# Pieces moved between the two score pairs of a step, key blocks shifted by 32 columns, and fewer filler matmuls

## The diff under test

Each step now runs: first score pair, pieces, filler (if any), second score pair, values. The pieces come from one generator, `pieces(b, s)`, from which the order of the ring is made as well. The transposes of q and k are two pieces in steps 10 and 11; the transposes of hn stand behind the values of step 0. Batches 0 to 2 have no filler and batch 3 has eleven; the two fillers of each gate piece and one at the start are gone. The key columns of `wqk` are rotated by 32, so that an operand piece reads q from one group of 32 rows and k from the next, with its four matmuls interleaved. ScalarE's copies for pieces stand between the two tanhs of a step, and VectorE's and GpSimd's lists are reordered.

```diff
-    GATE_STEP, TURN_STEP, OPERAND_STEPS, SUMS_STEP = 8, 9, (12, 13, 14, 15), 5
-    HEAT_SUMS = 2
-    PROJ_STEPS = (0, 2, 2, 1)
-    H2T_STEPS = (0, 6, 6, 3)
-    LOGIT_STEPS = (0, 8, 8, 5)
-    RANK_STEPS = (0, 14, 11, 7)
-    TURN_W_STEPS = (0, 13, 11, 8)
-    HEAT_STEPS = (5, 6, 7, 8, 9, 10, 11, 12, 14)
-    HEAT_LAST = (1, 2, 3, 4, 5, 6, 7, 8, 9, 10, 11, 12, 13, 14, 15)
-    FIRST_STEPS = (1, 4, 5)
+    H_STEP, QKV_STEPS, SUMS_STEPS = 0, (2, 3, 4, 5), (8, 6, 6, 6)
+    GATE_STEP, TURN_STEPS, OPERAND_STEPS = 8, (10, 11), (12, 13, 14, 15)
+    FIRST_STEPS = (1, 6, 9)
+    PROJ_STEP = 1
+    H2T_STEPS = (0, 7, 7, 5)
+    LOGIT_STEPS = (0, 9, 9, 7)
+    RANK_STEPS = (0, 15, 13, 9)
+    TURN_W_STEPS = (0, 12, 12, 8)
+    HEAT_STEPS = ((), (), (), (2, 3, 4, 6, 8, 10, 11, 12, 13, 14, 15))
+    KSHIFT = 32
...
             def prep_operand(b, i):
-                rows = slice(32 * i, 32 * i + 32)
                 pe.wait_ge(*freed("kT", b))
-                for name, a in (("q", 0), ("k", 1)):
-                    r = claim(name, b, i)
-                    mm(r[:], spread[rows, 2 * a], qkT_hi[rows, a], start=True, stop=False)
-                    mm(r[:], spread[rows, 2 * a + 1], qkT_lo[rows, a], start=False, stop=True
-                       ).then_inc(ring_full, 1)
+                q, k = claim("q", b, i), claim("k", b, i)
+                qrows = slice(32 * i, 32 * i + 32)
+                krows = slice(32 * ((i + 1) % QUADS), 32 * ((i + 1) % QUADS) + 32)
+                mm(q[:], spread[qrows, 0], qkT_hi[qrows, 0], start=True, stop=False)
+                mm(k[:], spread[krows, 2], qkT_hi[krows, 1], start=True, stop=False)
+                mm(q[:], spread[qrows, 1], qkT_lo[qrows, 0], start=False, stop=True).then_inc(ring_full, 1)
+                mm(k[:], spread[krows, 3], qkT_lo[krows, 1], start=False, stop=True).then_inc(ring_full, 1)
...
                 for s in range(STEPS):
-                    scores(b, s)
+                    scores(b, s, 0)
+                    for name, *key in pieces(b, s):
+                        piece(name, *key)
+                    if s in HEAT_STEPS[b]:
+                        mm(AV[:], zeros[:], warm[:], start=False, stop=False)
+                    scores(b, s, 1)
                     if b == s == 0:
                         heat(AV[:], HEAT_START[3])
                     if s > 0:
                         values(b, s - 1)
-                        if s in (HEAT_STEPS if more else HEAT_LAST):
-                            mm(AV[:], zeros[:], warm[:], start=False, stop=False)
                     elif b > 0:
                         values(b - 1, STEPS - 1)
...
+                    if s == H_STEP and b + 1 < B:
+                        prep_hn(b + 1)
```

More of the change, by code:

```diff
@@ L58, in adaln_block @@
     STEPS = QUADS * TT
-    GATE_STEP, TURN_STEP, OPERAND_STEPS, SUMS_STEP = 8, 9, (12, 13, 14, 15), 5
+    H_STEP, QKV_STEPS, SUMS_STEPS = 0, (2, 3, 4, 5), (8, 6, 6, 6)
+    GATE_STEP, TURN_STEPS, OPERAND_STEPS = 8, (10, 11), (12, 13, 14, 15)
+    FIRST_STEPS = (1, 6, 9)
     HEAT_START = (6, 20, 8, 4)
-    HEAT_SUMS = 2
-    PROJ_STEPS = (0, 2, 2, 1)
-    H2T_STEPS = (0, 6, 6, 3)
-    LOGIT_STEPS = (0, 8, 8, 5)
-    RANK_STEPS = (0, 14, 11, 7)
-    TURN_W_STEPS = (0, 13, 11, 8)
-    HEAT_STEPS = (5, 6, 7, 8, 9, 10, 11, 12, 14)
-    HEAT_LAST = (1, 2, 3, 4, 5, 6, 7, 8, 9, 10, 11, 12, 13, 14, 15)
+    PROJ_STEP = 1
[4 more added lines that the diff above has]
+    HEAT_STEPS = ((), (), (), (2, 3, 4, 6, 8, 10, 11, 12, 13, 14, 15))
     LAST_CENTER, LAST_NORM, LAST_TURN, LAST_LOGIT, LAST_RANK = 0, 1, 2, 3, 5
-    FIRST_STEPS = (1, 4, 5)
     MODS_FIRST = 4
     NG = 2 * HEADS
+    KSHIFT = 32
+    KHEADS = KSHIFT // HD
     PROJ = 3 * D + NG
@@ L343, in adaln_block, with pieces @@
         operand_uses(0, 0)
+        def pieces(b, s):
+            more = b + 1 < B
+            if more and s == H_STEP:
+                yield "h", b + 1
+            if b >= 1 and s == PROJ_STEP:
+                yield "wo", b - 1
+            if more and s in QKV_STEPS:
+                yield "qkv", b + 1, QKV_STEPS.index(s)
+            if b == 0 and s in FIRST_STEPS:
+                yield "operand", b, 1 + FIRST_STEPS.index(s)
+            if s == SUMS_STEPS[b]:
+                yield "gate", b
+            if b >= 1 and s == H2T_STEPS[b]:
+                yield "h2T", b - 1
+            if b >= 1 and s == LOGIT_STEPS[b]:
+                yield "logit", b - 1
+            if more and s in TURN_STEPS:
+                yield "turn", b + 1, TURN_STEPS.index(s)
+            if b >= 1 and s == RANK_STEPS[b]:
+                yield "rank", b - 1
+            if more and s in OPERAND_STEPS:
+                yield "operand", b + 1, OPERAND_STEPS.index(s)
@@ L344, in adaln_block @@
         for b in range(B):
-            more = b + 1 < B
             for s in range(STEPS):
[L347 to L371, removed]
@@ L372, in adaln_block @@
+                for name, *key in pieces(b, s):
+                    if name == "operand":
+                        operand_uses(*key)
+                    elif name == "turn":
+                        use(("qT", "kT")[key[1]], key[0])
+                    else:
+                        use(name, *key)
+                    if name == "gate":
+                        use("csum", b)
+                    if name == "h":
+                        use("hn", b + 1)
         use("wo", B - 1)
@@ L385, in _ @@
             sp.dma_start(wqk[:, 0:D], w_q).then_inc(s_wqkv, 16)
-            sp.dma_start(wqk[:, D:2 * D], w_k).then_inc(s_wqkv, 16)
+            sp.dma_start(wqk[:, D + KSHIFT:2 * D], w_k[:, 0:D - KSHIFT]).then_inc(s_wqkv, 16)
+            sp.dma_start(wqk[:, D:D + KSHIFT], w_k[:, D - KSHIFT:D]).then_inc(s_wqkv, 16)
             sp.dma_start(wv[:], w_v).then_inc(s_wqkv, 16)
@@ L477, in _ @@
                    allow_small_or_imprecise_dtypes=True).then_inc(consts_ready, 1)
-            pool.wait_ge(s_wqkv, 48)
+            pool.wait_ge(s_wqkv, 64)
             g.tensor_copy(wvp.rearrange("p (j i d) -> p i j d", j=LANES, i=QUADS),
@@ L576, in _ @@
             unit_qk(1)
-            norm(2, 0)
             pool.wait_ge(mod_ready, 1)
@@ L583, in _ @@
             gated(1)
+            norm(2, 0)
             norm(2, 1)
@@ L587, in _ @@
             weights(3)
-            weights(4)
             norm2(0)
             squares(2, 0)
+            weights(4)
             squares(2, 1)
+            weights(5)
             second_rows(0)
-            weights(5)
             unit_qk(2)
-            norm(3, 0)
             weights(6)
             gated(2)
+            norm(3, 0)
             norm(3, 1)
+            residual(1)
             weights(7)
-            residual(1)
             store_rows(0, (0,))
-            weights(8)
             norm2(1)
             squares(3, 0)
+            weights(8)
             squares(3, 1)
+            weights(9)
             second_rows(1)
-            weights(9)
             unit_qk(3)
@@ L667, in full, with turned_qk @@
                 return R[:, ring_bank(*key)]
[L669 to L678, removed]
+            def turned_qk(b, a):
+                r = full(("qT", "kT")[a], b)
+                if b >= 1:
+                    act.wait_ge(ring_full, USE[("k", b - 1, QUADS - 1)] + 1)
+                if b == 0:
+                    act.wait_ge(spread_ready, 1)
+                nc.scalar.activation(qkT_hi[:, a], r[:], ACT.Copy).then_inc(hi_ready, 1)
             def operand(b, i):
@@ L709, in _ @@
             gates(0)
-            turned_qk(0)
+            turned_qk(0, 0)
+            turned_qk(0, 1)
             operand(0, 0)
@@ L722, in _ @@
                                      scale=SHARPNESS).then_inc(tanh_ready, 1)
-                    if b == 0 and s in FIRST_STEPS:
-                        operand(0, 1 + FIRST_STEPS.index(s))
+                        if pr == 0 and b == 0 and s in FIRST_STEPS:
+                            operand(0, 1 + FIRST_STEPS.index(s))
+                        if pr == 0 and more and s in TURN_STEPS:
+                            turned_qk(b + 1, TURN_STEPS.index(s))
+                        if pr == 0 and more and s in OPERAND_STEPS[:3]:
+                            operand(b + 1, OPERAND_STEPS.index(s))
+                    if more and s == OPERAND_STEPS[3]:
+                        operand(b + 1, 3)
                     if s == GATE_STEP and more:
                         gates(b + 1)
[L727 to L730, removed]
                     if b >= 1 and s == TURN_W_STEPS[b]:
@@ L785, in gate_columns @@
             def gate_columns():
-                dve.wait_ge(s_wqkv, 48)
+                dve.wait_ge(s_wqkv, 64)
                 dve.wait_ge(s_gates, 32)
@@ L936, in prep_gates @@
                 v.tensor_scalar(gate[:, :, 0:HEADS], gt[:, :, 0:HEADS], 0.375, 0.625, ALU.mult, ALU.add)
-                v.tensor_scalar(gate[:, :, HEADS:NG], gt[:, :, HEADS:NG], 0.1875, 0.3125, ALU.mult, ALU.add
```

(142 more changed lines are left out.)

## The computation

```python
B, T, D, HEADS, HD = 4, 512, 128, 16, 8
h = layernorm(x) * (1 + ca) + sa                  # mod = silu(c) @ wmod gives sa, ca, ga, sb, cb, gb
q, k = l2_normalize(layernorm(h, gamma, beta) @ w_q), l2_normalize(... @ w_k)
v = h @ w_v
resonance = 0.5 + 0.5 * tanh((q @ k.T - 0.27) * 15.0)            # per head, 512 x 512
gate_q, gate_k = 0.25 + 0.75 * sigmoid(q . g_q), 0.25 + 0.75 * sigmoid(k . g_k)
x = x + ga * (((resonance * gate_q * gate_k) @ v) @ w_o + b_o)
h = layernorm(x) * (1 + cb) + sb
x = x + gb * moe(h)      # 8 experts of 344 hidden columns, the top 2 of each row, softmax of their logits
```

## Where the time went without the edit

| what | value |
| --- | --- |
| time of the profiled execution / its span | 304.49 us / 302.4 us |
| attention, first tanh to the last tanh's start | 31.8 to 192.8 us |
| windows of 42.2, 40.5, 40.2 and 39.1 us (batches 0 to 3): PE busy | 39.84, 39.52, 39.15, 35.15 us |
| the same: ACT busy | 35.23, 33.90, 33.52, 31.30 us |
| granted TensorE clock in each of them | 1.00 |
| ACT idle before a tanh (L721), released by scores (L1353) | 23.9 us in 32 waits |
| filler matmuls in attention: AV<-warm,zeros / R<-warm | 42 / 8 |
| last row store of batch 2 issued, first gather issued, first transpose of a gathered tile | 188.81, 192.20, 194.88 us |

### Profiler output for the unedited kernel

One profiled execution on the slowest core, in us unless ns is written; L12 is line 12 of the kernel. 1 busy time (PEld: TensorE's weight loads), 2 busy tenths in 40 slices (PEclk: granted clock), 3 DMA queues, 4 the chain that ended last, 5 costly groups with the idle time before them and its releaser, 6 DMA issues.

```text
span 302.4 us, 6181 instructions
## 1 busy us (share of the span) xinstructions
PE 263.9 (87%) x1788; PEld 161.8 (54%) x1803; DVE 199.1 (66%) x666; ACT 187.7 (62%) x309; POOL 137.3 (45%) x179
## 2 busy tenths in 40 slices
PE   2789799999999999999998999889999999999600
PEld 1364444334544344544333422378899999999500
DVE  7879766975589896886836355197764545545246
ACT  2262587999678998688995689633444554554200
POOL 6210923581154436349774117523677554454500
PEclk9999999999999999999999999999999999999955
DMA  5300063011101001001111001122233332200083
GB/s 120 108 1 0 2 165 96 0 48 50 41 7 47 24 6 57 25 23 34 37 54 57 24 7 50 46 65 72 73 108 94 93 84 66 60 30 37 35 285 140
DMA packets 19928, 17.93 MB, mean 59 GB/s; under 512 B 4233, under 2 KB 16585, under 8 KB 19897
## 3 DMA queue, kind: packets, MB, share of 16 engines
q1 hardware_dynamic: 15656, 11.75, 14.1%
q0 software_dynamic: 2272, 4.72, 4.4%
q10 hardware_dynamic: 1968, 1.07, 1.2%
HBM read 10.75 MB, written 6.78 MB: 58 GB/s over the span
## 4 chain that ended last, share of the span: by engine, by line
PE 62%; DVE 19%; ACT 7%; issue 7%; DMA 2%; POOL 0%; POOLq 0%; DVEq 0%; ACTq 0%
PE AV L1366 13%; PE S L1353 8%; PE R L1504 7%; ACT tanh L721 5%; PE AV L1491 3%; PE R L1336 3%; PE S L1472 3%; PE R L1315 3%; PE R L1301 3%; PE S L1477 2%; PE S L1473 2%; PE S L1474 2%; PE S L1476 2%; PE S L1475 2%; PE R L1491 2%
## 5 line engine op out<-in xcount | busy, mean ns | idle before, releaser
L721 ACT ACTIVATE tanh<-S 128x1024 f32<-128x1024 f32 x128 | 123.4, 1027 | 24.5 <-PE S L1353 23.9
L1366 PE MATMUL AV<-tanh,gvz 128*32 128x512 f32 x512 | 68.4, 605 | 0.3 <-issue 0.3
L1353 PE MATMUL S<-QA,KA 32*128 32x512 f32 x256 | 51.7, 489 | 4.2 <-ACT tanh L721 3.0
L632 POOL DMA_INDIRECT yrows<-proj,qkT x39 | 37.5, 960 | 34.8 <-DVE proj L1273 31.6
L748 ACT ACTIVATE sg<-S 128x344 f32<-128x344 f32 x39 | 17.9, 458 | 42.4 <-PE S L1477 42.4
L1264 DVE SCALAR_TENSOR_TENSOR hid<-sg,qkT,S 128x344 f32<-128x344 f32 x39 | 22.3, 572 | 30.0 <-ACT sg L748 29.7
L558 POOL DMA_INDIRECT xrows<-h2x,addr x32 | 31.3, 980 | 23.0 <-DVE h2x L1028 13.8
L1504 PE MATMUL R<-wd,hidT 128*128 (+1 forms) x234 | 32.6, 275 | 0.0
L1353 PEld LDWEIGHTS S<-QA,KA 32*128 32x128 f32 x256 | 21.6, 181 | 18.3 <-ACT tanh L721 11.8
L485 POOL TENSOR_TENSOR rstd<-ve,mhalf 128x4 f32<-128x4 f32 x12 | 12.5, 1045 | 41.2 <-DVE ve L820 41.1
L1504 PEld LDWEIGHTS R<-wd,hidT 128*128 128x128 f32 (+1 forms) x234 | 29.2, 191 | 0.2 <-issue 0.2
(11 more groups left out here) (200 smaller groups left out, 541.7 us busy)
## 6 DMA issues: line engine op xcount, KB each, us to landing
qkT<-xrows SPq DMA_DIRECT2D x39, 66.0 KB, 1.9
wraw<-in_L_ffn_Wg SPq DMA_DIRECT2D x8, 172.0 KB, 2.4
wraw<-in_L_ffn_Wu SPq DMA_DIRECT2D x8, 172.0 KB, 2.2
xin<-in_L_attn_x SPq DMA_DIRECT2D x4, 256.0 KB, 3.2
wd<-in_L_ffn_Wd SPq DMA_DIRECT2D x8, 128.0 KB
room<-yrows SPq DMA_DIRECT2D x4, 256.0 KB, 4.4
gvz<-yrows ACTq DMA_DIRECT2D x4, 256.0 KB, 5.1
out_x<-xin SPq DMA_DIRECT2D x4, 256.0 KB, 2.0
```

What stands on the lines that cost most here:

```text
L632: pool.indirect_dma_start(yrows, bass.IndirectOffsetOnAxis(ap=xg.bitcast(I32)[:, j % XRING, D:D + 1], axis=0), yv[:, j % YRING], None).the ...
L721: a.activation(tanh[:, n % 4], S[:, pr], ACT.Tanh, bias=-THRESHOLD * SHARPNESS, scale=SHARPNESS).then_inc(tanh_ready, 1)
L1353: last = mm(S[:, pr, u], KA[r0:r0 + 32, i, kt * P:(kt + 1) * P], QA[r0:r0 + 32, i, :], start=True, stop=True)
L1366: last = mm(AV[32 * lane:32 * lane + 32, :], gvz[:, kt, i, lane], tanh[:, n % 4, lane % 2], start=s == 0, stop=s == STEPS - 1)
```

## On the chip

The kernel now needs 1.2% more time.

The changed kernel takes 310.02 us (median of four runs, 308.41 to 318.19) against 306.36 us of the kernel before. The ratio is 1.012, with a 95% interval of 1.0073 to 1.0168: a little slower, within 2%. The run of 318.19 us had a clearly lower granted clock (0.924, the others 0.955 to 0.963), and the ratio is taken without it. The profiled execution took 308.41 us, with a span of 306.3 us against 302.4 us.

A forecast was written before the change was run, and what follows sets the result against it. TensorE and ScalarE were taken to hold each other in attention. Savings of 7 (fillers), 7 (operand pieces) and 4 us (filled gaps), less 8 (split pairs) and 2 us (end), gave 8 us less: 298 us, range 290 to 305.

The forecast's parts named there:

- the two savings of 7 us each: In attention: removing fillers was to save 7 us, and overlapping matmul pairs in 16 operand pieces another 7 us.
- removes 11.6 us; I count 7 us: Removed TensorE fillers: 31 of 0.32 us and 8 of about 0.22 us, counted as 7 us saved.
- operand pieces, "7 us": With q and k on different row groups, matmul pairs overlap, saving about 0.46 us in each of 16 pieces.
- a step with little work for TensorE is ScalarE's: Attention steps: two tanhs take about 1.95 us, so a step without a piece is ScalarE's, one with a piece TensorE's.
- 4 us more: Pieces between score pairs fill the wait for a tanh and let TensorE lag without starving ScalarE: 4 us gained.
- cost of "8 us": Splitting score pairs adds up to 0.43 us in some 32 steps with full-height pieces; half already split, so 8 us lost.
- I count 2 us: At the end, batch 2's ranks move from step 7 to 9 with the gather already just in time: 2 us lost.
- the other side: Fillers stood idle, changeover costs 14 us against 7 us of operands, end loses 2 us: 315 us; slower had chance 0.07.
- busy 95%: In attention, TensorE was taken as busy 95% of the windows of batches 0 to 2.

## Looking back

### Why the prediction was wrong

**The direction.** The forecast was 298 us and faster; measured were 310.02 us, 1.2% slower, outside the range of 290 to 305 us. The main cause of the slowdown is the new order within a step, with the pieces between the two score pairs: with the order alone undone the changed kernel takes 304.35 us, 5.7 us less. A lone pair of 32-row scores holds TensorE 0.43 us before a 128-row matmul may start, just as long as four scores do together. A projection step therefore went from 2.34 or 2.52 us to 2.76 us, twelve times, which is about 4 us by itself, and ScalarE waits for scores 26.7 us in 62 waits instead of 19.5 us in 32. What kept the forecast gain away is a second thing: the two savings of 7 us each did not arrive.

**The step that failed: fillers, "removes 11.6 us; I count 7 us", and operand pieces, "7 us".** The prediction turned TensorE's saved time into kernel time. Alone, taking the fillers of batches 0 to 2 out of the kernel before gave 0.9 us (ratio 0.9978, 0.9942 to 1.0015), and the interleaved operand pieces alone gave 0.9 us (0.9984, 0.9946 to 1.0022); neither can be told from nothing. The prediction itself said that a step with little work for TensorE is ScalarE's, but it counted only the two tanhs, 1.95 us. In operand steps ScalarE also copies for 0.60 us, so the step is about 2.5 us however fast the operand piece is; TensorE's waits for a tanh rose from 11.8 to 17.4 us instead. For the fillers a batch with full clock shows the same: some 3.3 us less TensorE work in it, 0.6 us less time.

**The order: a gain of "4 us more" for filling the gap between the pairs, against a cost of "8 us".** The mechanism of the cost was right: a lone pair holds TensorE as long as four scores. The net, 4 us lost, was near the measured 5.7 us, and no run separates the two terms. The traces speak against the gain: where a full-height piece matters, TensorE is the limit and the four scores already ran together, with no gap; where the pairs stood apart, ScalarE was the limit. In the changed kernel pairs are apart in 61 of 64 steps, in the kernel before in 32, and ScalarE's waits for scores grew.

**The end: "I count 2 us" for the later ranks.** In the profiled executions it is 0.9 us: the first expert matmul comes 5.0 us after the last tanh's start instead of 4.1 us. Overlooked was that an earlier end of attention is not passed on. With the order undone attention ended 3.5 us earlier than in the kernel before, and the first expert matmul started only 0.3 us earlier, because it waits for the stores and the gather of batch 2's rows. With the order undone and batch 3's pieces put back at their earlier steps besides, the kernel took 305.24 us, the same.

**The clock, named only on the other side.** It did fall: the mean granted clock is 0.957 (median of the three runs that the ratio uses) against 0.965 (25 runs). By 0.008 x 306 us x 2 that is about 5 us more at half clock. What it costs can be read in batch 1 of the changed kernel: 10.3 us at half clock made two steps 3.8 us longer, so that 5 us cost, as an estimate from that, some 2 of the 3.8 us by which the medians differ. In the two profiled executions it weighs more: the low stretches cost 3.8 and about 1.2 us there, and the spans differ by 3.9 us. The 5.7 us of the order are its whole effect, the clock's part in them included. Two batches with full clock in both kernels show 1.7 and 1.4 us of it directly. In part the rest is that the low stretch fell where TensorE was the limit. How large that part is, and whether the order draws the stretch there, is open. With the fillers put back the mean rose to 0.964 and the kernel took 311.83 us: they cost what the clock returns.

**A reading.** TensorE was "busy 95%" in all four windows together; in those of batches 0 to 2 it was 96%. Nothing in the sum hangs on it.

Put together: order +5.7 us, and so everything else in the change -1.9 us (304.35 against 306.2 us), where the prediction had 4 us lost by the order and 12 us gained by the rest (7 and 7 gained, 2 lost at the end).

### What to carry to other kernels

Time taken off one engine counts only in steps where that engine, with all its small jobs, is the longest; add up the other engine's whole step, copies included, before counting it. Matmuls on row groups are cheap only side by side: count how often the sequence goes from 32-row to 128-row matmuls, and price each crossing from two adjacent starts. A piece placed between two halves of a producer must never wait for a slow engine, or the wait goes straight to the consumer. Equal mean clocks do not make two executions equal: look where the low stretches fall, and compare stages that have the full clock in both.

### What was not expected of the hardware

- Leaving the column-tiled value matmuls costs less than leaving a lone 32-row pair. The eight value matmuls go in two groups of four, 0.45 us apart; from the second group to the next matmul of another kind it is 0.54 us, to 32-row scores and to 128-row projections alike, so 0.09 us more. From a lone 32-row pair to 128 rows it is 0.43 us against 0.23 us to more 32-row work, so 0.20 us more.
- The granted clock fell in the changed kernel from 101.0 to 111.3 us, though TensorE was busy 9.98 of the 10.2 us up to there; in the kernel before it was busy 10.04 us of the same window, and the clock stayed full. Busy time in the profile did not foretell it. What did is open.
- A low stretch of 3.4 us at about 16 us appeared in four of the eight profiled executions of this study, among kernels whose TensorE program up to there is the same. Their first tanh came at 33.0 to 33.3 us, in the other four at 31.4 to 31.8 us. One of the four is the kernel before without its fillers, so the stretch is not the change's.
